# Gate chains at other places, and three experts' gate rows spread by TensorE, in an attention and expert layer

## The diff under test

Unit 0: TensorE turns x1 in turn 13 instead of 12 and the gates in turn 15 instead of 14, and it uses bank_kv instead of bank_m for them; VectorE's whole chain of gates stands in turn 14 behind the row maxima, where it had been divided between turn 13 and the start of turn 14. The chain has three operations over all 256 pairs a partition instead of five (a subtraction, a comparison with a table of ties, a sum), and its division comes last. Unit 1: the first three operations stand in step 3, the others in step 4. TensorE turns the gates in step 4 instead of 5.

For unit 1's first three routed experts (n = 10, 11, 12) the gates are also split into three bf16 values each, turned together into 24 rows (rows3), and a bf16 product of a column of ones and zeros with those rows puts the gate row on all partitions in PSUM. VectorE multiplies it with x1t. The transfers of these three rows are gone, and GpSimd leaves out these three products.

```diff
+        BY_PE = (NE + 1, NE + 2, NE + 3)
...
-                for e in range(EXPERTS):
+                for e in range(len(BY_PE) if u else 0, EXPERTS):
                     sp.dma_start(gate_b[u][:, e, :], gate_dram[u, e].partition_broadcast(P)).then_inc(gate_in[u][e], 16)
...
             def scale_x(n):                      # GpSimd
                 u, e = n // NE, n % NE
-                if e == 0:
+                if e == 0 or n in BY_PE:
                     return
...
+            def turn_gates3():                   # TensorE, step 4
+                pe.wait_ge(gate3_ready, 1)
+                pe.wait_ge(z1_ready, SEQS * TILES)
+                for t in range(UT):
+                    last = mm(bank_o[0:VALS_OF_GATE * EXPERTS, t * P:(t + 1) * P], gate3[:, t].rearrange("p v e -> p (v e)"), ident_bf[:])
+                last.then_inc(rows3_done, 1)
+
+            def widen(n):                        # TensorE, steps 6, 7, 8
+                pe.wait_ge(pick_ready, 1)
+                pe.wait_ge(rows3_ready, 1)
+                if wide_bank(n) is bank_m:
+                    pe.wait_ge(gate_rows_ready, UNITS)
+                elif BY_PE.index(n):
+                    pe.wait_ge(xe_ready[n % 2], scaled(n - 2))
+                e = ORDER[n % NE]
+                mm(wide_bank(n)[:], pick_bf[0:VALS_OF_GATE * EXPERTS, e:e + 1].to_broadcast([VALS_OF_GATE * EXPERTS, P]),
+                   rows3[:]).then_inc(gate_wide, 1)
...
-                if i == 13:
-                    gate_logits(0)
...
-                if i == 14:
-                    turn_gates(0)
...
+                if i == 13:
+                    turn_x1(0)
+                if i == 15:
+                    turn_gates(0)
                 if i >= 2:
                     values(i - 2)
-                if i == 12:
-                    turn_x1(0)
+                if i == 13:
+                    gate_logits(0)
...
-                if n == 5:
+                if n == 4:
+                    turn_gates3()
                     turn_gates(1)
+                if n + 4 in BY_PE:
+                    widen(n + 4)
...
+            def copy_rows3():                    # ScalarE, step 4
+                act.wait_ge(rows3_done, 1)
+                act.activation(rows3[:], bank_o[0:VALS_OF_GATE * EXPERTS, :], ACT.Copy).then_inc(rows3_ready, 1)
...
+            def gates_rank(u):                   # VectorE
                 dve.wait_ge(lexp_ready, u + 1)
...
+                other, own = lexp[:].unsqueeze(2).to_broadcast(over_ee), lexp[:].unsqueeze(3).to_broadcast(over_ee)
+                gate_chain(u, dve.tensor_tensor(ahead_by[:], other, own, ALU.subtract), 2)
+                gate_chain(u, dve.tensor_tensor(better[:].rearrange("p t e f -> p t (e f)"), ahead_by[:].rearrange("p t e f -> p t (e f)"),
+                                                tables["tie_at"].unsqueeze(1).to_broadcast([P, UT, EXPERTS ** 2]), ALU.is_gt), 3)
+                gate_chain(u, dve.tensor_reduce(rank8[:], better[:], AX_X, ALU.add), 4)
+
+            def gates_weigh(u):
+                gate_chain(u, dve.tensor_reduce(lsum[:], lexp[:], AX_X, ALU.add), 5)
+                gate_chain(u, dve.reciprocal(linv[:], lsum[:]), 6)
+                gate_chain(u, dve.scalar_tensor_tensor(picked[:], rank8[:], 1.5, lexp[:], ALU.is_lt, ALU.mult), 7)
+                dve.tensor_tensor(gate[:], picked[:], linv[:].unsqueeze(2).to_broadcast(over_e), ALU.mult).then_inc(gate_ready, 1)
+
+            def gates_part(u):                   # with a wait between each two
+                dve.tensor_copy(gate3[:, :, 0, :], gate[:]).then_inc(gate3_step, 1)
...
+                dve.tensor_tensor(gate_rest[:], gate[:], gate3[:, :, 0, :], ALU.subtract).then_inc(gate3_step, 1)
...
+                dve.tensor_copy(gate3[:, :, 1, :], gate_rest[:]).then_inc(gate3_step, 1)
...
+                dve.tensor_tensor(gate3[:, :, 2, :], gate_rest[:], gate3[:, :, 1, :], ALU.subtract).then_inc(gate3_ready, 1)
+
+            def scale_x(n):
+                dve.wait_ge(gate_wide, BY_PE.index(n) + 1)
+                dve.wait_ge(x_lo_ready[n % 2], n // 2)
+                dve.tensor_tensor(x_of(n), x1t[:, n // NE, :], wide_bank(n)[:], ALU.mult).then_inc(xe_ready[n % 2], 1)
...
                 if i >= 3:                       # VectorE, turns
                     normalise(i - 3)
-                if i == 13:
-                    gates_shift(0)
-                if i == 14:
-                    gates_choose(0)
+                if i < TURNS:
+                    maxima(i)
                 if i == 12:
                     shift1(0)
-                if i < TURNS:
-                    maxima(i)
+                if i == 14:
+                    gates_shift(0)
...
-                if i == 13:
-                    gates_softmax(0)
+                if i == 14:
+                    gates_rank(0)
+                    gates_weigh(0)
...
                 if n == 3:                       # VectorE, steps
                     gates_shift(1)
+                    gates_rank(1)
                 if n == 4:
-                    gates_softmax(1)
-                    gates_choose(1)
+                    gates_weigh(1)
+                    gates_part(1)
+                if n + 3 in BY_PE:
+                    scale_x(n + 3)
```

More of the change, by code:

```diff
@@ L62 @@
 BIG = -MASKED
+VALS_OF_GATE = 3
 CONST_PARTS = [("ident", P), ("before", P), ("seen", P), ("future", P), ("future0", P), ("minus_same", P),
-               ("slot", KEEP), ("times", QB), ("lower8", EXPERTS * EXPERTS), ("head", SLOTS)]
+               ("slot", KEEP), ("times", QB), ("tie_at", EXPERTS * EXPERTS), ("head", SLOTS), ("pick", EXPERTS)]
 def shape_constants():
@@ L85, in shape_constants @@
         "times": np.where(np.arange(QB)[None, :] == r, KEEP - np.arange(QB)[None, :], 1),
-        "lower8": np.broadcast_to(np.tril(np.ones((EXPERTS, EXPERTS)), -1).reshape(1, -1), (P, EXPERTS ** 2)),
+        "tie_at": np.broadcast_to(-1e-37 * np.tril(np.ones((EXPERTS, EXPERTS)), -1).reshape(1, -1), (P, EXPERTS ** 2)),
+        "pick": (r % EXPERTS == np.arange(EXPERTS)[None, :]) & (r < VALS_OF_GATE * EXPERTS),
         "head": (r % SLOTS == np.arange(SLOTS)[None, :]),
@@ L181, in post_ln_layer @@
         linv = sb("linv", [P, UT])
-        score = sb("score", [P, UT, EXPERTS])
+        picked = sb("picked", [P, UT, EXPERTS])
+        ahead_by = sb("ahead_by", [P, UT, EXPERTS, EXPERTS])
         better = sb("better", [P, UT, EXPERTS, EXPERTS])
-        equal = sb("equal", [P, UT, EXPERTS, EXPERTS])
         rank8 = sb("rank8", [P, UT, EXPERTS])
         gate = sb("gate", [P, UT, EXPERTS])
+        pick_bf = sb("pick_bf", [P, EXPERTS], BF16)
+        gate3 = sb("gate3", [P, UT, VALS_OF_GATE, EXPERTS], BF16)
+        gate_rest = sb("gate_rest", [P, UT, EXPERTS])
+        rows3 = sb("rows3", [VALS_OF_GATE * EXPERTS, UTOK], BF16)
         gate_rows = sb("gate_rows", [EXPERTS, UTOK])
@@ L245, in post_ln_layer @@
         stats_done, mv_ready, x1_ready, shift_ready = sem("stats_done"), sem("mv_ready"), sem("x1_ready"), sem("shift_ready")
+        pick_ready, gate3_ready, rows3_done, rows3_ready = sem("pick_ready"), sem("gate3_ready"), sem("rows3_done"), sem("rows3_ready")
+        gate_wide, gate3_step = sem("gate_wide"), sem("gate3_step")
         gate_step, lsub_ready, gate_ready = sem("gate_step"), sem("lsub_ready"), sem("gate_ready")
@@ L254, in post_ln_layer @@
         var_done, rstd_ready = sem("var_done"), sem("rstd_ready")
-        var2_done, rstd2_ready, xe_ready = sem("var2_done"), sem("rstd2_ready"), sem("xe_ready")
+        var2_done, rstd2_ready = sem("var2_done"), sem("rstd2_ready")
+        xe_ready = [sem("xe_ready0"), sem("xe_ready1")]
         N_WEIGHTS = 4
@@ L311, in mask_of, with turned_bank, logit_bank, wide_bank @@
             return mask0[:] if k == 0 else mask[:, s, k - 1, :]
+        def turned_bank(u):
+            return bank_kv[0] if u == 0 else bank_m
+        def logit_bank(u):
+            return bank_kv[1] if u == 0 else bank_m
         def banks_of(n):
             return bank_a if n % 2 == 0 else bank_b
+        def wide_bank(n):
+            return bank_m if BY_PE.index(n) % 2 else bank_o
+        def scaled(n):
+            return n // 2 if n % 2 == 0 else (n + 1) // 2 - n // (NE + 1)
         def x_of(n):
@@ L432, in scale_x @@
                 wait(pool, x_lo_ready[n % 2], n // 2)
-                pool.tensor_tensor(x_of(n), x1t[:, u, :], gate_b[u][:, ORDER[e], :], ALU.mult).then_inc(xe_ready, 1)
+                pool.tensor_tensor(x_of(n), x1t[:, u, :], gate_b[u][:, ORDER[e], :], ALU.mult).then_inc(xe_ready[n % 2], 1)
             def lower_x(n):
@@ L631, in turn_x1 @@
                 pe.wait_ge(x1_ready, u + 1)
-                use_bank_m(x1t_ready, u + 1)
+                if u == 0:
+                    pe.wait_ge(mask_ready, nth(0, NCAND))
+                else:
+                    use_bank_m(x1t_ready, u + 1)
                 for t in range(UT):
```

(56 more changed lines are left out.)

## What the kernel has to compute

```python
x = layernorm(x + attention(x))        # x: (16, 512, 128), 16 heads, 64 kept keys a query
x = layernorm(x + experts(x))          # 8 routed experts, top 2, and a shared one

scores = softmax(x @ gate_w.T)                       # (tokens, 8)
top_scores, sel = top_k(scores, 2)
routed_in = x[token_idx] * top_scores_sorted[:, None]
for e in range(8):
    xe = where(eid == e, routed_in, 0)
    out_routed += where(eid == e, (silu(xe @ w1[e]) * (xe @ w3[e])) @ w2[e], 0)
out = (silu(x @ w1s) * (x @ w3s)) @ w2s + out_routed
```

## Baseline

| | |
|---|---|
| time, median of 3 | 173.12 us (172.53 to 173.16) |
| profiled execution | 173.09 us |
| its span on the slowest core (core 1) | 171.3 us |
| spans of the eight cores | 161.2 to 171.3 us |
| PE busy | 132.1 us (77%) |
| DVE busy | 105.2 us (61%) |
| POOL busy | 90.9 us (53%) |
| ACT busy | 66.6 us (39%) |

### Its profile

The page is one execution under the profiler, slowest core; times in us unless marked ns, Lnnn a source line. Parts: engine busy times, 40 slices in busy tenths (PEclk is TensorE's granted clock), DMA queues, the critical chain, the costliest instruction groups (busy, mean ns, idle before and its releaser), DMA issues.

```text
span 171.3 us, 4800 instructions; the slowest of 8 cores (161.2 to 171.3 us)
## 1 busy us (share of the span) xinstructions
PE 132.1 (77%) x1950; PEld 97.8 (57%) x1950; DVE 105.2 (61%) x268; ACT 66.6 (39%) x142; POOL 90.9 (53%) x105
## 2 busy tenths in 40 slices
PE   1715749899999999996827996959949909999920
PEld 1211216567777777774725775749837808888820
DVE  7028464447779988986693645675774229559342
ACT  2501134124444555558421235179606133255200
POOL 8703504989996679987434380476600053853020
PEclk9999999999999999999995589999987995799996
DMA  6684116940000000000000494000000890002002
GB/s 156 70 203 110 29 23 118 279 131 4 4 6 6 4 0 4 6 4 4 0 4 4 154 182 161 0 4 0 0 0 4 151 312 31 2 2 61 0 0 61
DMA packets 11239, 9.81 MB, mean 57 GB/s; under 512 B 5569, under 2 KB 8386, under 8 KB 11218
## 3 DMA queue, kind: packets, MB, share of 16 engines
q1 hardware_dynamic: 10640, 9.25, 21.6%
q10 hardware_dynamic: 578, 0.26, 0.9%
HBM read 7.97 MB, written 0.56 MB: 50 GB/s over the span
## 4 chain that ended last, share of the span: by engine, by line
PE 27%; DVE 13%; issue 7%; ACT 3%; POOL 2%; POOLq 1%; DVEq 0%; ACTq 0%
PE bank_b L483 8%; PE bank_kv L483 7%; PE bank_a L483 5%; PE bank_o L483 4%; DVE probs L1040 2%; ACT x L782 2%; DVE equal L1021 1%; PE bank_m L483 1%; DVE rowmax L938 1%; PE bank_m L647 1%; DVE rden L944 1%; DVE q_hl L1034 1%; DVE equal L1019 1%; PE bank_m L634 1%; POOL xe L433 1%
## 5 line engine op out<-in xcount | busy, mean ns | idle before, releaser
L397 POOL TENSOR_TENSOR maxmask<-rowmax,mask 128x512 bf16<-128x512 f32 x32 | 32.6, 1038 | 17.5 <-PE bank_b L483 10.9
L433 POOL TENSOR_TENSOR xe<-xt_sb,gate_b 128x512 f32<-128x512 f32 x16 | 21.0, 1320 | 19.9 <-DMA gate_b<-gate_dram 14.0
L775 ACT ACTIVATE probs<-bank_b 128x512 f32<-128x512 f32 x32 | 17.5, 595 | 18.1 <-PE bank_b L483 18.1
L483 PE MATMUL bank_kv<-w_sb,probs 128*128 128x128 f32 x144 | 20.9, 293 | 3.8 <-DVE probs L1040 3.8
L938 DVE TENSOR_REDUCE rowmax<-bank_a 128x4 f32<-128x512 f32 x32 | 20.5, 681 | 5.4 <-PE bank_a L483 5.4
L483 PEld LDWEIGHTS bank_kv<-w_sb,probs 128*128 128x128 f32 x144 | 20.1, 205 | 6.5 <-DVE probs L1040 5.1
L483 PE MATMUL bank_b<-qbd_hl,kt_hi 32*128 32x256 f32 x128 | 17.9, 361 | 0.9 <-issue 0.5
L483 PE MATMUL bank_a<-q_hl,w_hi 128*128 128x512 f32 x36 | 12.8, 440 | 4.5 <-DVE q_hl L1034 4.5
L1034 DVE TENSOR_TENSOR q_hl<-xe,q_hl 128x512 fp32r<-128x512 f32 x15 | 12.0, 799 | 5.7 <-ACT q_hl L815 5.5
L483 PE MATMUL bank_kv<-wkvs_sb,xt_sb 128*64 128x257 f32 (+1 forms) x28 | 11.5, 499 | 4.4 <-DMA xt_sb<-in_x_t 4.4
L483 PE MATMUL bank_a<-mask,minus_same_bf 32*128 32x512 bf16 x64 | 14.2, 439 | 0.6 <-ACT kt_bf L766 0.6
(11 more groups left out here) (123 smaller groups left out, 295.7 us busy)
## 6 DMA issues: line engine op xcount, KB each, us to landing
gate_b<-gate_dram SPq DMA_DIRECT2D x16, 256.0 KB, 7.2
gate_b<-in_w SPq DMA_DIRECT2D x2, 576.0 KB, 5.9
qbd_hl<-q_hl SPq DMA_DIRECT2D x8, 96.0 KB, 2.1
w_sb<-in_w SPq DMA_DIRECT2D x1, 576.0 KB, 8.4
xt_sb<-in_x_t SPq DMA_DIRECT2D x2, 256.0 KB, 6.8
xn_sb<-in_x SPq DMA_DIRECT2D x2, 256.0 KB, 11.1
out_y<-xn_sb SPq DMA_DIRECT2D x4, 128.0 KB, 1.9
table<-in_consts SPq DMA_DIRECT2D x1, 482.0 KB, 9.0
```

The lines of the kernel that those rows point to most:

```text
L397: pool.tensor_tensor(maxmask[:, i % 2, g], rowmax[:, i % 2, g].unsqueeze(2).to_broadcast([P, PAIRS, P]), mask_of(s, k).unsqueeze(1).to_bro ...
L433: pool.tensor_tensor(x_of(n), x1t[:, u, :], gate_b[u][:, ORDER[e], :], ALU.mult).then_inc(xe_ready, 1)
L483: return pe.matmul(out_, lhs, rhs, start=start, stop=stop, skip_group_check=True)
L775: act.activation(probs[:, i % 2, PER_BANK * g:PER_BANK * (g + 1)].rearrange("p h q -> p (h q)"), bank_b[g][:], ACT.Exp, scale=SCALE).then_ ...
```

## A guess before measuring

TensorE was taken to set the end where the change acts, with the holes before it winnable: 6.8 + 3 + 2 - 2.5 = 9.3 us off 173.1, giving 163.8 us, range 160.5 to 168.5 us.

## Measured

New time over old: 0.946, so faster.

The changed kernel takes 164.11 us (median of four runs, 162.59 to 165.16) against 173.01 us for the kernel before: a ratio of 0.946, with a 95% interval of 0.937 to 0.955. The profiled execution took 164.34 us, with a span of 162.5 us on the slowest core, now core 6; the spans of the eight cores are 156.0 to 162.5 us.

What follows compares the result with a forecast made beforehand.

Steps and rivals of the forecast that it cites:

- the hole ahead of unit 1's routed experts: Start of unit 1's routed experts: 4.3 us of hole and about 2.5 us of slow products gone, 6.8 us.
- the attention: TensorE's 4.30 us wait for VectorE in turn 14: chain behind the maxima, two 1 us operations fewer, 2 us off.
- unit 1's chain: Hole of 2.44 us ahead of hidden in step 5 and a slow down after it: about 3 us off.
- the late rows of unit 0: Counter-case: unit 0's rows land after TensorE wants expert 1, VectorE delays steps 8 to 10, time 174 us.
- 1.5 us of TensorE: Cost set against the gains: turning the split gates and three widening products, about 1.5 us of TensorE.
- GpSimd late for expert 13: Cost at unit 0's second norm: three more products on VectorE there make GpSimd late, about 1 us.

## Review

### Why the prediction was right

The forecast was 163.8 us (160.5 to 168.5), and the kernel took 164.11 us. The total was right, and some terms of the sum were not, with errors that cancelled, which is luck. On the slowest cores (core 1 before, core 6 after), which set the time, the hole ahead of unit 1's routed experts gave the 6.8 us counted, but the attention gave 7.0 us where 2 had been counted (28.8 to 21.8), unit 1's chain lost 0.2 us instead of winning 1.5 net (16.7 to 16.9), and the late rows of unit 0, which the sum left out, cost 3.5 us (5.9 to 9.4).

**The main cause.** (Up n is the first pair of products of expert step n, down n the second; steps 0 to 8 are unit 0, 9 to 17 unit 1.) The 9 us came in two parts of about the same size. In the attention, the work of unit 0's norm and gates on VectorE stood ahead of the row maxima that every turn waits for, and the change puts it behind them. On all cores the time from the maxima of turn 11 to the first up fell, from 27.1 to 21.8 us in the median. With unit 0's places alone put back (on VectorE, TensorE and ScalarE together) 3.7 of those 5.3 us came back, and the kernel took 167.65 us, so the places are worth 3.5 us by the medians, and 2.1 us by the profiled executions. That it is VectorE's order is read from the trace, by its waits in front of the maxima (1.13 and 2.16 us); TensorE's program lost a wait of 1.70 us for ScalarE in the same turns, and no run separates the two. In unit 1, the chain of gates stands a step earlier. With all of unit 1's part put back the kernel took 168.15 us, so it is worth 4.0 us. What is left of the 9 us, 1.4 us (8.9 less 3.5 and 4.0), would go to the shorter arithmetic and to what the parts do to each other, which isn't shown apart; with unit 0's chain in its old arithmetic the kernel took 165.83 us, 1.7 us more.

**The hole ahead of unit 1's routed experts: right, for a reason that was half wrong.** The prediction took 6.8 us for it, from a hole of 4.32 us and 2.5 us of slow products behind it, first an up of 2.90 instead of 1.39 us, and gave the credit to the rows that TensorE spreads. On the slowest core of before the stretch from up 9 to up 12 did fall from 14.2 to 7.4 us, 6.8 us. But the other cores had had less to lose (10.3 us in the median), and most of the credit belongs to the place. With the chain a step earlier and all eight rows still going by DRAM the kernel took 162.50 us, and side by side with the changed kernel on one chip 163.05 against 162.97 us. The product with ones at the chain's old place took 166.08 us, 2.1 us under the 168.15 us of neither. From up 9 to up 12 a core took 7.4 us with the product alone, 8.3 us with the place alone, and 10.3 us with neither, in the median. The product closes the hole on every core (in the kernel after, the row for expert 10 stands in PSUM 5.5 us ahead of up 10, where the prediction had some 8 us); the place alone leaves part of it on some (up to 11.1 us, against 13.0 us with neither), and wins because it adds nothing to the steps before.

**The chain of unit 1: wrong in size.** The prediction took 3 us off steps 4 to 9 and put 1.5 us of TensorE against it. The stretch from up 4 to up 9 went from 16.7 to 16.5 us. The shortening was there: with the new place and no product with ones the stretch took 12.9 us, 3.8 us less. The split of the gates, two turns and the widening products took 3.6 us of it back (16.5 less 12.9), where 1.5 us had been counted. The step that failed is that TensorE's wait for the chain, 2.44 us before, was taken as gone. It is 2.00 us in the kernel after (core 6), and 0.15 us with the place alone (core 3 of that run), since the four operations of the split stand at the end of the chain that TensorE waits for in step 4:

```profile
121.70 0.52 PE L508 MATMUL bank_o<-ident_bf,gate 128*24 128x128 bf16 x4 [2.00 <-DVE gate L1095]
```

```profile
120.23 0.60 PE L680 MATMUL bank_m<-table,gate 128*8 128x128 f32 x4 [0.15 <-DVE gate L1082]
```

So 1.85 of the missing 2 us are VectorE's (2.00 less 0.15). Behind the wait, up 6 took 2.40 us in the chain that ended last, where an up at full clock takes 1.39 us; the granted clock from 122.8 to 126.3 us was 0.65. In the kernel after, on core 6, the split runs from 119.84 to 121.64 us, and its first operation, on 32 elements a partition, takes 1.13 us:

```profile
119.62 0.19 DVE L1084 TENSOR_TENSOR gate<-picked,linv 128x32 f32<-128x32 f32 x1
119.68 1.26 POOL L458 TENSOR_TENSOR xe<-xt_sb,gate_b 128x512 f32<-128x512 f32 x1
119.84 1.13 DVE L1089 CAST gate<-gate 128x32 bf16<-128x32 f32 x1
121.01 0.19 DVE L1091 TENSOR_TENSOR gate_rest<-gate 128x32 f32<-128x32 f32 x1
121.24 0.18 DVE L1093 CAST gate<-gate_rest 128x32 bf16<-128x32 f32 x1
121.45 0.19 DVE L1095 TENSOR_TENSOR gate<-gate_rest,gate 128x32 bf16<-128x32 f32 x1
```

**The attention: right in kind, too small.** The prediction took 2 us, from a wait of TensorE of 4.30 us in turn 14 and two operations of about 1 us each that fall away. It measured 5.3 us. The shorter arithmetic alone, with the places put back, is 1.6 us of that (27.1 to 25.5 us), about what was counted. The step that failed is that only turn 14 was looked at. In turn 12 the shift stood ahead of the maxima and waited 1.13 us for GpSimd, and in turn 13 the largest logits stood ahead of them and waited 2.16 us for TensorE; the maxima came 1.3 us earlier in each of these two turns (5.45 to 4.15 and 5.16 to 3.88 us apart), 1.8 us earlier in turn 14 and 0.6 us in turn 15.

**Unit 0's rows: left out of the sum.** The prediction named their late landing only as part of what might make it wrong (rows a turn late, VectorE full in steps 8 to 10, 174 us). It happened, at a smaller price: the first product of GpSimd for unit 0 waited 5.81 us for the transfer on the slowest core of after, and up 0 to up 1 grew from 6.0 to 7.6 us in the median and to 9.4 us on that core. In the median it went back to 5.9 us with the places put back.

**GpSimd late for expert 13: nothing in the median, 1 us on the slowest cores.** The prediction took 1 us off for it. From up 12 to the last matmul a core took 16.1 us after and 16.0 before in the median, but on the slowest cores it went from 15.0 to 16.1 us. In the kernel after (core 6) TensorE waits 0.22 us ahead of up 13 and 0.29 us ahead of down 14, while VectorE has unit 0's second norm; on core 1 before it waits at neither:

```profile
141.90 0.71 PE L508 MATMUL bank_b<-q_hl,w_hi 128*128 128x512 f32 x2 [0.22 <-DVE q_hl L1105]
...
148.38 1.16 PE L508 MATMUL bank_kv<-w_sb,probs 128*128 128x128 f32 x8 [0.29 <-DVE probs L1111]
```

### What to carry to other kernels

In a loop whose every turn waits for one operation of an engine, look at what its program has ahead of that operation, turn by turn: a wait for another engine, standing in front, lengthens the turn (here 1.3 us in each of two turns, for waits of 1.13 and 2.16 us), while the same operations behind it did not. Where the latency of a transfer makes a hole, starting its chain a step earlier did as well here as another route (163.05 and 162.97 us); try the earlier start alone first, since the other route brings work onto the engines that the chain already waits for. When the late transfer is moved away, look where the next one now lands.

### What the runs showed of the hardware

A cast of 32 elements a partition on VectorE took 1.13 us when it was issued inside a product of GpSimd, and 0.18 us otherwise. The cast and the product ended within 0.03 us of each other (119.84 and 1.13, 119.68 and 1.26). The operation `picked` does the same a little earlier, 0.80 us from 118.78, inside GpSimd's operation of 1.28 us from 118.26:

```profile
118.26 1.28 POOL L463 TENSOR_TENSOR q_hl<-xe,q_hl 128x512 fp32r<-128x512 f32 x1 [1.80 <-ACT q_hl L874]
...
118.78 0.80 DVE L1083 SCALAR_TENSOR_TENSOR picked<-rank,lexp 128x32 f32<-128x32 f32 x1
```

The Trainium skill, page "SBUF — State Buffer", section "Who interferes with whom", says that copies and casts of VectorE can take a pair of ports that it shares with GpSimd, that its operations with two inputs in SBUF contend there with a GpSimd instruction that reads SBUF, and that the one issued later is the one that blocks. The ends of these two pairs agree with that, and the second cast (0.18 us), with GpSimd idle, too.

How late the first repeated row of 256 KB lands differs from core to core and from run to run: GpSimd waited 2.5 to 5.8 us for it on the cores of the kernel after, and with the changed kernel's attention up 0 to up 1 was 5.9 to 9.5 us on the cores of four kernels that share it. That spread is larger than what the product with ones does to the time, and with four runs of each kernel and intervals of the ratios of 0.6 to 1.4% to either side, differences under 2 us are measured only roughly.
